# Cross-attention and gated feed-forward on 8 cores: fp32 projections of keys and two batches, weight sums on TensorE, full 128-row products, and new orders on every engine

## The chip, the cores and the metric

The kernel runs on all 8 cores of one Trainium2 chip. The 32 batches are split over the cores, four to a core, and no core talks to another. The metric is the device time of the slowest core in microseconds (us), the lower the better.

## The reference, cut to what matters

```python
def _layernorm(x, axis=-1, eps=1e-05): return (x - mean) / sqrt(var + eps)

# x: (32, 256, 256), y = ctx: (32, 77, 256), mask: (32, 77), all of it False
def _L0_xattn_ref(x, y, y_mask, W, b):
    x_proj = relu(einsum('bxd,ed->bxe', x, W) + b)
    y_proj = relu(einsum('byd,ed->bye', y, W) + b)
    scores = einsum('bxd,byd->bxy', x_proj, y_proj)
    scores = where(y_mask[:, None, :], -inf, scores)
    return einsum('bxy,byd->bxd', softmax(scores), y)

def _L0_ffn_ref(x, W_r, W_k, W_v, mu_r, mu_k):
    x_prev = x shifted by one token, the first row zero
    xr = mu_r * x + (1 - mu_r) * x_prev
    xk = mu_k * x + (1 - mu_k) * x_prev
    r = sigmoid(einsum('btc,dc->btd', xr, W_r))
    k = einsum('btc,dc->btd', xk, W_k)
    return r * einsum('btc,dc->btd', square(relu(k)), W_v)

x = x + _L0_xattn_ref(_layernorm(x), ctx, mask, W, b)
x = x + _L0_ffn_ref(_layernorm(x), W_r, W_k, W_v, mu_r, mu_k)
```

## The kernel before

A core holds 4 batches of 256 tokens; a batch is two tiles of 128 tokens. Each of the five engines has its list of steps written out by hand, and a step waits on semaphores for what it reads and for the bank it writes. The list is the order of the work: a step that waits holds up all that stands behind it on its engine. Steps are small functions named by what they do and take a batch `b` (0 to 3), and in the channel part a kind, K or R.

**Products.** A TensorE product of fp32 operands shows in the profile as two entries (x8 is four products). Most products avoid that: an operand `a` is split into `a_hi` (a cast to fp32r) and `a_lo = a - a_hi`, and three fp32r products `hi*hi`, `hi*lo` and `lo*hi` are added in PSUM (`parts3`, lines 700 to 702). The casts and subtractions are steps of ScalarE, VectorE and GpSimd: `inputs_high` and `inputs_low` for the transposed x (`xT`), `keys_high` and `keys_low` for the transposed keys (`yT`), `weight_high` and `weight_low`, `mix_high` and `mix_low`, `square_high` and `value_low` for the squared K. `PLAIN_K` names the batches whose channel K is computed in fp32 without parts.

**Attention.** The first layer norm isn't applied to x. `project_x` computes W x for a batch in three separate passes over four products each (HH, LH, HL, line 730), into a bank that a product of zeros with 512 columns has opened (line 725). `add_mean_bias` (line 737) adds minus the mean times the row sums of W, and the standard deviation times the bias, as a product over 6 partitions; `wb_rows` and `ms_rows` are these rows, made on ScalarE and GpSimd and turned by `transpose_wb` and `transpose_ms`. The row sums come from ScalarE, from a second copy of W (`w_nat`). `relu_u` and `relu_yp` move the projections to SBUF. `scores` adds a mask row (a bf16 product over one partition, line 765) and two fp32 products per tile (line 767). `greatest`, `scale_greatest` and `exponentials` make the softmax, whose factor is the inverse deviation `rstd1`; `transpose_prob`, `copy_probT` and `attend` (77 partitions) apply it, and `residual1` gives x1.

**Feed-forward.** `stats2`, `moments2`, `add_eps2` on VectorE and `spread2` on GpSimd give the second norm, `norm2` applies it, `transpose_z` turns the tiles. `scale_z` (ScalarE) and `add_before` (VectorE) form the mixes of a token with the one before. `channel_k` (line 814 in fp32), `relu_k`, the square, `channel_kv`, and `channel_r` with `tanh_r` follow, then `gate` and `residual2` on VectorE (line 591) or GpSimd (line 255), and the output leaves by SyncE, by batch, and for batch 3 by tile. All loads are issued by SyncE in one row, except the columns (`cols`) and the mask, which GpSimd issues.

Of the kernel before, what the change touches and what calls it, by code (L numbers as in the profile page):

```python
# [21 lines left out]
PAD = 96  # L22


PLAIN_K, PLAIN_R = (0, 2, 3), ()
SPLIT_NORM = (0, 2)
WARM = 10


def build_program():  # L30
# [8 lines left out]
    y_feat = dram("y_feat", [P, C, NB * K])  # L39
    w_in = dram("w_in", [4, P, C, D])  # L40
    columns = dram("columns", [P, 3, C])
    w_rows = dram("w_rows", [P, C, D])
    mask = dram("mask", [1, NB * K], U8)
# [3 lines left out]
    with es:  # L47
# [8 lines left out]
        zeros = sb("zeros", [P, 512], BF16)  # L56
        half, neg_half = sb("half", [P, T]), sb("neg_half", [P, T])
        w = sb("w", [P, 4, C, D])
        w_nat = sb("w_nat", [P, C, D])
        w_hi, w_lo = sb("w_hi", [P, 4, C, D], F32R), sb("w_lo", [P, 4, C, D], F32R)  # L60
        cols, rest_mu = sb("cols", [P, 3, C]), sb("rest_mu", [P, 2, C])
        mask_u8, mask_row = sb("mask_u8", [1, NB * K], U8), sb("mask_row", [1, NB * K], BF16)
        ones = sb("ones", [1, P], BF16)

# [3 lines left out]
        y = sb("y", [K, NB, D])  # L68
        yT = sb("yT", [P, C, NB * K])
        yT_hi, yT_lo = sb("yT_hi", [P, C, NB * K], F32R), sb("yT_lo", [P, C, NB * K], F32R)  # L70
        wb = sb("wb", [P, C, 2])
        wb_parts = sb("wb_parts", [P, C, PAD])
        wb_rows = sb("wb_rows", [ROWS, D], F32R)
        ms_parts = sb("ms_parts", [P, T, PAD])
        ms_rows = sb("ms_rows", [ROWS, NB, L], F32R)
# [8 lines left out]
        prob = sb("prob", [P, T, K])  # L84
        prob_sum, inv_sum = sb("prob_sum", [P, T]), sb("inv_sum", [P, T])
        probT = sb("probT", [K, T, P])
# [21 lines left out]
        yp_bank = [bank[4], bank[5]]  # L108
        wb_bank, ms_bank = bank[6], [bank[7], bank[6], bank[7], bank[6]]
        sc_bank = [bank[4], bank[5], bank[4], bank[5]]  # L110
        probT_bank = [bank[0], bank[1], bank[2], bank[3]]
# [7 lines left out]
        w_nat_loaded = sem("w_nat_loaded")  # L119
# [53 lines left out]
        def _(sp):  # L173
# [272 lines left out]
        def _(dve):  # L446
# [232 lines left out]
            for t in range(TB):  # L679
                gate(0, t)  # L680
# [262 lines left out]
```

## Time and profile before

| | us |
|---|---|
| median of 3 runs | 63.14 (62.64 to 64.08) |
| the profiled execution | 62.36 |
| its span, slowest core (core 3) | 60.7 |
| spans of the 8 cores | 58.2 to 60.7 |

The span runs from the first to the last instruction of a core; the profiled execution's time has 1.66 us more around it. All other numbers are read within the span of core 3 unless another core is named. The granted clock is TensorE's, as a share of 2.4 GHz: 1.00 is 2.4 and 0.50 is 1.2 GHz.

### The profile page before, as it was taken

What the parts mean: (1) busy time and instruction counts of PE and PEld (TensorE: products, weight loads), DVE (VectorE), ACT (ScalarE), POOL (GpSimd) and SP (SyncE); (2) the same over time, 40 slices, a digit from 0 to 9 for tenths busy, and PEclk for the clock granted to TensorE, in tenths of its full rate; (3) what the DMA queues carried; (4) which work ended last, traced back from release to release, by engine and by line L of the source; (5) the groups of instructions that cost most, each with busy time, mean ns of one, the idle gap of its engine ahead of it and who ended that gap; (6) DMA issues with size and microseconds to landing.
All of it is one profiled execution on the core that took longest, in us unless ns stands there. A gap on an engine that the chain in (4) does not pass through costs nothing.

```text
span 60.7 us, 1302 instructions; the slowest of 8 cores (58.2 to 60.7 us)
## 1 busy us (share of the span) xinstructions
PE 49.6 (82%) x304; PEld 40.9 (67%) x304; DVE 42.0 (69%) x121; ACT 30.2 (50%) x76; POOL 30.7 (51%) x51
## 2 busy tenths in 40 slices
PE   0899720799999999799997999997969999999300
PEld 0336510698878887577874789995949889998100
DVE  1420044772983929998698998989597799999830
ACT  0804008427531812623769997957638866940000
POOL 4949604987059187827320089877940070800800
PEclk9999999855999999999999999999999999999995
DMA  0785889999840000000000000000000000004444
GB/s 0 174 244 68 200 302 336 352 273 273 271 155 16 16 0 5 0 0 0 5 0 0 0 0 0 11 0 5 0 0 0 0 0 0 0 39 144 166 185 167
DMA packets 2895, 5.17 MB, mean 85 GB/s; under 512 B 379, under 2 KB 635, under 8 KB 2888
## 3 DMA queue, kind: packets, MB, share of 16 engines
q1 hardware_dynamic: 2824, 5.09, 27.6%
q8 instruction: 3, 0.05, 0.4%
q0 software_dynamic: 64, 0.00, 0.3%
q14 instruction: 4, 0.03, 0.2%
HBM read 4.04 MB, written 1.05 MB: 84 GB/s over the span
## 4 chain that ended last, share of the span: by engine, by line
PE 57%; DMA 12%; DVE 8%; issue 8%; ACT 3%; SPq 3%; DVEq 2%; POOL 2%; ACTq 0%; POOLq 0%
DMA yT<-y_feat 12%; PE bank L814 9%; PE bank L730 7%; PE bank L767 6%; PE bank L700 5%; PE bank L747 5%; PE bank L702 5%; PE bank L701 5%; PE bank L783 4%; PE bank L737 3%; DVE xn L545 2%; PE bank L775 2%; DVE exp_bias L513 2%; PE bank L797 2%; POOL rstd L243 2%
## 5 line engine op out<-in xcount | busy, mean ns | idle before, releaser
L259 POOL TENSOR_TENSOR mix_r_lo<-mix_r,mix_r_hi 128x512 fp32r<-128x512 f32 x3 | 3.8, 1271 | 8.1 <-DVE mix_r_hi L560 4.2
L474 DVE BATCH_NORM_STATS2 bn<-x 128x6 f32<-128x256 f32 x8 | 3.0, 418 | 5.7 <-DMA x<-x_tok 5.6
L814 PE MATMUL bank<-mix_k,w 128*128 128x256 f32 x24 | 5.6, 382 | 0.0
L767 PE MATMUL bank<-yp,xp 128*128 128x77 f32 x32 | 5.4, 290 | 0.0
L858 PE MATMUL bank<-zeros 128*128 128x512 bf16 x10 | 3.8, 560 | 1.7 <-POOL zeros L200 1.7
L214 POOL TENSOR_TENSOR xT_lo<-xT,xT_hi 128x512 fp32r<-128x512 f32 x3 | 3.8, 1273 | 2.3 <-DVE ve L485 2.3
L814 PEld LDWEIGHTS bank<-mix_k,w 128*128 128x128 f32 x24 | 4.4, 190 | 0.7 <-issue 0.2
L269 POOL TENSOR_TENSOR w_lo<-w,w_hi 128x512 fp32r<-128x512 f32 x3 | 4.2, 1402 | 1.3 <-DVE w_hi L460 1.3
L225 POOL TENSOR_TENSOR mv<-ve,half 128x2 f32<-128x2 f32 x4 | 2.8, 697 | 4.0 <-DVE ve L485 4.0
L265 POOL TENSOR_TENSOR k_lo<-k_act,k_hi 128x512 fp32r<-128x512 f32 x3 | 3.9, 1288 | 1.9 <-DVE k_act L569 1.9
L700 PE MATMUL bank<-w_hi,mix_r_hi 128*128 128x256 f32 x16 | 4.8, 297 | 0.0
L700 PE MATMUL bank<-w_hi,k_hi 128*128 128x256 f32 x16 | 4.7, 294 | 0.0
L371 ACT ACTIVATE mix_k<-bank,cols 128x256 f32<-128x256 f32 x8 | 3.4, 480 | 2.6 <-PE bank L797 2.6
L243 POOL TENSOR_TENSOR rstd<-ve,neg_half 128x2 f32<-128x2 f32 x4 | 3.1, 782 | 2.8 <-DVE ve L540 2.8
L701 PE MATMUL bank<-w_lo,k_hi 128*128 128x256 f32 x16 | 4.5, 281 | 0.0
L702 PE MATMUL bank<-w_hi,k_lo 128*128 128x256 f32 x16 | 4.5, 280 | 0.0
L702 PE MATMUL bank<-w_hi,mix_r_lo 128*128 128x256 f32 x16 | 4.5, 280 | 0.0
L701 PE MATMUL bank<-w_lo,mix_r_hi 128*128 128x256 f32 x16 | 4.5, 279 | 0.0
L767 PEld LDWEIGHTS bank<-yp,xp 128*128 128x128 f32 x32 | 4.2, 190 | 0.4
L338 ACT ACTIVATE xp<-bank 128x512 f32<-128x512 f32 x4 | 2.4, 593 | 4.0 <-PE bank L737 4.0
L545 DVE TENSOR_SCALAR xn<-x,mv,rstd 128x256 f32<-128x256 f32 x6 | 3.9, 675 | 0.7 <-POOL rstd L243 0.7
L783 PE MATMUL bank<-y,probT 77*128 77x256 f32 x16 | 4.1, 378 | 0.0
(110 smaller groups left out, 146.5 us busy)
## 6 DMA issues: line engine op xcount, KB each, us to landing
w<-w_in SPq DMA_DIRECT2D x4, 256.0 KB, 9.6
xT<-x_feat SPq DMA_DIRECT2D x4, 256.0 KB, 8.5
x<-x_tok SPq DMA_DIRECT2D x4, 256.0 KB, 8.6
out<-xp SPq DMA_DIRECT2D x3, 256.0 KB, 2.1
yT<-y_feat SPq DMA_DIRECT2D x1, 308.0 KB, 7.5
y<-y_tok SPq DMA_DIRECT2D x1, 308.0 KB
w_nat<-w_rows SPq DMA_DIRECT2D x1, 256.0 KB, 6.5
out<-xp SPq DMA_DIRECT2D x2, 128.0 KB, 2.0
```

The costliest lines, as they stand in the source:

```text
L214: pool.tensor_tensor(xT_lo[:, b], xT[:, b], xT_hi[:, b].bitcast(F32), ALU.subtract).then_inc(xT_lo_ready[b], 1)
L243: pool.tensor_tensor(rstd2[:, q], ve2[:, q], neg_half[:, q], ALU.pow).then_inc(rstd2_ready, 1)
L265: pool.tensor_tensor(k_lo[:, b], k_act[:, b], k_hi[:, b].bitcast(F32), ALU.subtract).then_inc(k_lo_ready[b], 1)
L269: pool.tensor_tensor(w_lo[:, m], w[:, m], w_hi[:, m].bitcast(F32), ALU.subtract).then_inc(w_lo_ready[m], 1)
L545: dve.tensor_scalar(xn2[:, g, :], x1[:, g, :], mv2[:, g, 0:1], rstd2[:, g:g + 1], ALU.subtract, ALU.mult).then_inc(xn2_ready[g], 1)
L700: pe.matmul(o, st_hi(c), mv_hi(c), start=(c == 0), stop=False)
L701: pe.matmul(o, st_hi(c), mv_lo(c), start=False, stop=False)
L702: i = pe.matmul(o, st_lo(c), mv_hi(c), start=False, stop=(c == chunks - 1))
L730: pe.matmul(u_bank[b][:, e * L:(e + 1) * L], kind[0][:, XP, c, e * P:(e + 1) * P], kind[1][:, b, c], start=False, stop=False)
L767: i = pe.matmul(o, xp[:, c, b * L + t * P:b * L + (t + 1) * P], yp[:, c, b * K:(b + 1) * K], start=False, stop=(c == C - 1))
L783: i = pe.matmul(by_tile(attn_bank[b])[:, t, :], probT[:, TB * b + t, :], y[:, b, :], start=True, stop=True)
L814: i = pe.matmul(o, w[:, WK, c, q], mix[K_][:, b, c], start=(c == 0), stop=(c == C - 1))
```

## The change

The transposed keys and x of batches 0 and 1 are projected in fp32, without parts (`PLAIN_X`), so `keys_high`, `keys_low` and `inputs_high` and `inputs_low` of these batches go. Batches 2 and 3 keep three products, interleaved chunk by chunk, and open their bank with the mean rows in place of the zeros. The row sums of W are a TensorE product with a tile of minus ones (`sum_weights`); the load of `w_rows` goes. Products that covered 6, 77 or 96 rows or columns now cover 128, with zeros in the rest. Columns and mask travel in one load with the keys. The mask rows of two batches are written by one bf16 product of 308 columns (`open_scores`) and the products of `scores` are added onto them. `PLAIN_K` loses batch 3. Steps move between engines: `weight_high`, cast of WV to ScalarE, `relu_u(0)`, `copy_probT(3)`, `scale_z(3)` and shifts to VectorE, `mix_high` of R of batch 0 to GpSimd, and further ones; second residuals are shared tile by tile by VectorE and GpSimd. The lists of all five engines are in a new order.

```diff
-PLAIN_K, PLAIN_R = (0, 2, 3), ()
+PLAIN_X, PLAIN_K, PLAIN_R = (0, 1), (0, 2), ()
+MEAN_LAST = (0, 1)
...
-            pool.dma_start(cols[:, :, :], columns).then_inc(cols_loaded, 16)
-            pool.dma_start(mask_u8[:, :], mask).then_inc(mask_loaded, 16)
+            pool.memset(minus_one[:, :], -1.0).then_inc(minus_one_ready, 1)
+            pool.memset(prob[:, :, K:], 0.0).then_inc(prob_pad_ready, 1)
...
+            def scale_z(b):
+                dve.wait_ge(zT_done, b + 1)
+                for i in (K_, R_):
+                    for c in range(C):
+                        dve.tensor_scalar(mix[i][:, b, c], zT_bank[b][:, c * L:(c + 1) * L], cols[:, MU_R + i, c:c + 1],
+                                          None, ALU.mult).then_inc(scaled_ready[b], 1)
...
+            def sum_weights():
+                pe.wait_ge(minus_one_ready, 1)
+                pe.wait_ge(w_loaded[XP], 16)
+                for e in range(C):
+                    for c in range(C):
+                        i = pe.matmul(wb_bank[:, D + e * P:D + (e + 1) * P], w[:, XP, c, e * P:(e + 1) * P], minus_one[:, :],
+                                      start=(c == 0), stop=(c == C - 1))
+                i.then_inc(w_sum_done, 1)
...
+            def project_x(b):
+                if b in PLAIN_X:
+                    pe.wait_ge(w_loaded[XP], 16)
+                    pe.wait_ge(xT_loaded[b], 16)
+                else:
+                    pe.wait_ge(w_lo_ready[XP], 1)
+                    pe.wait_ge(xT_lo_ready[b], 1)
+                mean_first = b not in MEAN_LAST
...
                 for e in range(C):
+                    o, q = u_bank[b][:, e * L:(e + 1) * L], slice(e * P, (e + 1) * P)
+                    if mean_first:
+                        pe.matmul(o, wb_rows[:, q], ms_rows[:, b, :], start=(e == 0), stop=False, skip_group_check=True)
                     for c in range(C):
-                        pe.matmul(u_bank[b][:, e * L:(e + 1) * L], kind[0][:, XP, c, e * P:(e + 1) * P], kind[1][:, b, c],
-                                  start=False, stop=False)
+                        if b in PLAIN_X:
+                            i = pe.matmul(o, w[:, XP, c, q], xT[:, b, c], start=(c == 0 and e == 0 and not mean_first), stop=(c == C - 1),
+                                          skip_group_check=True)
+                        else:
...
+            def project_y(e):
+                pe.wait_ge(w_loaded[XP], 16)
+                pe.wait_ge(yT_loaded, 16)
+                for c in range(C):
+                    i = pe.matmul(yp_bank[e][:, 0:NB * K], w[:, XP, c, e * P:(e + 1) * P], yT[:, c],
+                                  start=(c == 0), stop=(c == C - 1))
+                i.then_inc(yp_done, 1)
+
+            def open_scores(j):
+
+                pe.wait_ge(ones_ready, 1)
+                pe.wait_ge(mask_ready, TB)
+                pe.matmul(sc_bank[j][:, 0:2 * TB * K], ones[:, :], mask_row[:, 2 * j:2 * j + 2], start=True, stop=True)
...
                 for t in range(TB):
-                    o = sc_bank[b][:, t * K:(t + 1) * K]
-                    pe.matmul(o, ones[:, :], mask_row[:, b * K:(b + 1) * K], start=True, stop=False)
```

TensorE's head, before: the warm-up products, the projection of batch 0 in three passes, those of the keys, then batch 1.

```order
L858 MATMUL bank<-zeros 128x512 x10
L725 MATMUL bank<-zeros 128x512
L730 MATMUL bank<-xT_hi,w_hi 128x256 x4
L730 MATMUL bank<-xT_hi,w_lo 128x256 x4
L730 MATMUL bank<-xT_lo,w_hi 128x256 x4
L747 MATMUL bank<-yT_hi,w_hi 128x308 x4
L709 MATMUL bank<-ident,wb_parts 96x128 x2
L747 MATMUL bank<-yT_hi,w_lo 128x308 x4
L717 MATMUL bank<-ident,ms_parts 96x128 x2
L747 MATMUL bank<-yT_lo,w_hi 128x308 x4
```

The same place of TensorE after the change (`keys` is the packed load of keys, columns and mask).

```order
L892 MATMUL bank<-zeros 128x512 x10
L722 MATMUL bank<-minus_one,w 128x128 x4
L738 MATMUL bank<-ident,ms_parts 128x128 x2
L782 MATMUL bank<-keys,w 128x308 x4
L790 MATMUL bank<-mask_row,ones 128x308 x2
L730 MATMUL bank<-ident,wb_parts 128x128 x2
L760 MATMUL bank<-xT,w 128x256 x4
L774 MATMUL bank<-ms_rows,wb_rows 128x256 x2
```

The keys now stand ahead of batch 0, and the weight sums and mask rows are new there. The list of loads on SyncE before:

```order
L175 DMA w<-w_in 128x512
L176 DMA xT<-x_feat 128x512
L177 DMA x<-x_tok 128x512
L178 DMA w_nat<-w_rows 128x512
L179 DMA yT<-y_feat 128x616
L180 DMA xT<-x_feat 128x512
L181 DMA x<-x_tok 128x512
```

And after:

```order
L187 DMA x<-x_tok 128x512
L188 DMA w<-w_in 128x512
L189 DMA keys<-keys_in 128x699
L190 DMA x<-x_tok 128x512
L191 DMA x<-x_tok 128x512
L192 DMA xT<-x_feat 128x512
L193 DMA xT<-x_feat 128x512
```

The first transposed x went from second to sixth place, the keys from fifth to third; w (WK) and w (WV) stand ninth and tenth now, x and xT of batch 3 eleventh and twelfth, WR thirteenth and y last. GpSimd before, from the third norm step to the second value-low step of the feed-forward part:

```order
L259 TENSOR_TENSOR mix_r_lo<-mix_r,mix_r_hi 128x512
L259 TENSOR_TENSOR mix_k_lo<-mix_k,mix_k_hi 128x512
L259 TENSOR_TENSOR mix_r_lo<-mix_r,mix_r_hi 128x512
L243 TENSOR_TENSOR rstd<-ve,neg_half 128x2
L249 TENSOR_SCALAR shift<-mv 128x1
L251 TENSOR_TENSOR shift<-shift,rstd 128x1
L265 TENSOR_TENSOR k_lo<-k_act,k_hi 128x512
```

And after:

```order
L253 TENSOR_TENSOR rstd<-ve,neg_half 128x2 x3
L257 CAST mix_r_hi<-mix_r 128x512
L266 TENSOR_TENSOR mix_r_lo<-mix_r,mix_r_hi 128x512
L266 TENSOR_TENSOR mix_k_lo<-mix_k,mix_k_hi 128x512
L266 TENSOR_TENSOR mix_r_lo<-mix_r,mix_r_hi 128x512
L253 TENSOR_TENSOR rstd<-ve,neg_half 128x2
L272 TENSOR_TENSOR k_lo<-k_act,k_hi 128x512 x2
```

The norm step of batch 2 went ahead of the mixes, a cast came in, and the shifts left for VectorE.

## Rows read from the trace of the kernel before

**Rows 1.** The first page: busy time of engines; clock and GB/s in 40 slices.

```profile
PE 49.6 (82%) x304; PEld 40.9 (67%) x304; DVE 42.0 (69%) x121; ACT 30.2 (50%) x76; POOL 30.7 (51%) x51
...
PEclk9999999855999999999999999999999999999995
...
GB/s 0 174 244 68 200 302 336 352 273 273 271 155 16 16 0 5 0 0 0 5 0 0 0 0 0 11 0 5 0 0 0 0 0 0 0 39 144 166 185 167
```

**Rows 2.** The cores: span, mean granted clock of TensorE.

```profile
core 3: 60.7 us, clock 0.961
core 4: 58.2 us, clock 0.993
```

**Rows 3.** Windows: stretch, length, busy PE, PEld, DVE, ACT, POOL, clock, DMA.

```profile
14.70:56.70 42.00, 40.12 (x266) 34.51 (x265) 35.60 (x103) 25.21 (x63) 20.27 (x29) 1.00 0.09 30
25.00:58.20 33.20, 30.15 (x202) 26.35 (x201) 29.55 (x80) 20.64 (x49) 15.47 (x17) 1.00 0.05 17
```

**Rows 4.** Timeline of TensorE: start, duration, instruction, idle time before it.

```profile
11.08 0.91 PE L747 MATMUL bank<-yT_hi,w_hi 128*128 128x308 f32 x4 [3.09 <-DVE yT_hi L469]
...
14.79 0.94 PE L730 MATMUL bank<-xT_hi,w_hi 128*128 128x256 f32 x4
```

**Rows 5.** Timeline of TensorE, core 4.

```profile
12.66 0.82 PE L730 MATMUL bank<-xT_hi,w_hi 128*128 128x256 f32 x4
```

**Rows 6.** Timelines of VectorE and ScalarE: what waited for the third, sixth, seventh load.

```profile
8.39 0.75 DVE L474 BATCH_NORM_STATS2 bn<-x 128x6 f32<-128x256 f32 x2 [3.92 <-DMA x<-x_tok]
...
11.34 0.63 ACT L316 ACTIVATE xT_hi<-xT 128x512 fp32r<-128x512 f32 x1 [0.89 <-DMA xT<-x_feat]
...
12.20 0.75 DVE L474 BATCH_NORM_STATS2 bn<-x 128x6 f32<-128x256 f32 x2 [0.36 <-DMA x<-x_tok]
```

**Rows 7.** The chain that ended last: start, time until the next piece, what.

```profile
17.52 0.14 PE bank L765
17.66 0.60 PE bank L767 x4
...
18.99 0.43 PE bank L737 x2
19.42 0.32 PE bank L725
...
25.41 1.11 PE bank L730 x8
...
30.30 0.45 PE bank L797 x4
...
36.51 0.22 PE bank L775 x2
...
47.25 3.45 PE bank L814 x16
...
55.32 0.12 PE bank L701
```

**Rows 8.** Timelines of VectorE and GpSimd around 20 and 23 us.

```profile
19.89 0.16 DVE L513 TENSOR_TENSOR exp_bias<-neg_max,rstd 128x2 f32<-128x2 f32 x1
...
22.68 1.27 POOL L269 TENSOR_TENSOR w_lo<-w,w_hi 128x512 fp32r<-128x512 f32 x1
22.77 1.20 DVE L513 TENSOR_TENSOR exp_bias<-neg_max,rstd 128x2 f32<-128x2 f32 x1
```

**Rows 9.** Timelines of VectorE and GpSimd at the end.

```profile
54.74 0.74 DVE L591 TENSOR_TENSOR xp<-th,x 128x256 f32<-128x256 f32 x2
...
56.29 1.26 POOL L255 TENSOR_TENSOR xp<-th,x 128x512 f32<-128x512 f32 x1 [3.35 <-DVE th L585]
...
57.07 1.11 DVE L591 TENSOR_TENSOR xp<-th,x 128x256 f32<-128x256 f32 x2
```

**Rows 10.** Window of core 5, columns as in rows 3.

```profile
17.50:24.50 7.00, 7.00 (x31) 6.15 (x30) 3.30 (x14) 2.66 (x10) 5.23 (x11) 0.52 0.03 6
```

More of the change, by code:

```diff
@@ L38, in build_program @@
     y_tok = dram("y_tok", [K, NB, D])
-    y_feat = dram("y_feat", [P, C, NB * K])
+    keys_in = dram("keys_in", [P, KEYS])
     w_in = dram("w_in", [4, P, C, D])
-    columns = dram("columns", [P, 3, C])
-    w_rows = dram("w_rows", [P, C, D])
-    mask = dram("mask", [1, NB * K], U8)
     out = dram("out", [NB, P, TB, D], kind="ExternalOutput")
@@ L307, in weight_sums @@
             def weight_sums():
-                act.wait_ge(w_nat_loaded, 16)
-                for c in range(C):
-                    act.activation(xn2[:, c, :], w_nat[:, c, :], ACT.Copy, scale=-1.0,
-                                   accum_out=wb[:, c, 0:1]).then_inc(wb_ready, 1)
+                act.wait_ge(w_sum_done, 1)
+                act.activation(wb[:, :, 0], wb_bank[:, D:].rearrange("p (c n) -> p c n", c=C)[:, :, 0], ACT.Copy).then_inc(wb_ready, 1)
             def inputs_high(b):
@@ L752, in scores @@
+            def open_scores(j):
+                pe.wait_ge(ones_ready, 1)
+                pe.wait_ge(mask_ready, TB)
+                pe.matmul(sc_bank[j][:, 0:2 * TB * K], ones[:, :], mask_row[:, 2 * j:2 * j + 2], start=True, stop=True)
             def scores(b):
-                if b < 2:
-                    for e in range(C):
-                        pe.wait_ge(yp_ready[e], 1)
-                else:
+                for e in range(C):
+                    pe.wait_ge(yp_ready[e], 1)
+                if b >= 2:
@@ L926 @@
         tokens, keys = x[own].reshape(T * P, D), ctx[own]
+        keys_in = np.zeros((P, KEYS), dtype=np.float32)
+        keys_in[:, 0:YT] = keys.reshape(NB * K, C, P).transpose(2, 1, 0).reshape(P, YT)
+        keys_in[:, YT:YT + COLS] = columns.reshape(P, COLS)
+        keys_in[0, YT + COLS:] = np.ascontiguousarray(mask[own][[0, 2, 1, 3]]).reshape(-1).view(np.float32)
         in_maps.append({
@@ L930 @@
             "y_tok": np.ascontiguousarray(keys.transpose(1, 0, 2)),
-            "y_feat": np.ascontiguousarray(keys.reshape(NB * K, C, P).transpose(2, 1, 0)),
+            "keys_in": keys_in,
             "w_in": np.ascontiguousarray(w_in),
-            "columns": np.ascontiguousarray(columns),
-            "mask": np.ascontiguousarray(mask[own].reshape(1, NB * K)),
-            "w_rows": np.ascontiguousarray(np.asarray(L0_xattn_W).reshape(C, P, D).transpose(1, 0, 2)),
         })
```

449 lines of the change are left out of this document (221 added, 228 removed).

## The prediction

> **What bounds the kernel now.** I read the first page, then the cores, the windows, the timelines of the engines and the chain of waits, which gives the time a piece holds the path. TensorE is busy 82% of the span, VectorE 69% [rows 1]. From 14.7 to 56.7 us TensorE is idle for only 1.9 us [rows 3], so between head and tail its own work sets the end. Three things lie around this. In the head TensorE waits 3.09 us for the split keys and starts batch 1 at 14.79 us on core 3, at 12.66 on core 4 [rows 4, 5]: the clock stood at its lower level (1.2 GHz) just then on core 3 and never fell on core 4, whose span is 58.2 against 60.7 us [rows 1, 2]. VectorE is the second engine: 29.55 of 33.2 us busy from 25 us on [rows 3]. In the tail VectorE and GpSimd add a residual at the same time, and that pair takes 1.11 us [rows 9].
>
> The profiled execution took 62.36 us, 1.66 over its span; the median is 63.14. I subtract from the median.
>
> **The head.** Now x of batch 0 and the weights load first, then the packed keys. Batch 0 goes fp32, without high and low parts, so TensorE needs only the transposed x, whose load is now the sixth, as that of batch 1 was. That sixth landed at 11.34 us [rows 6]. Ahead of it and with it stand 1630 KiB instead of 1588 (five of 256 and one of 350, against five of 256 and one of 308), 42 KiB more, and the seventh load, of 256 KiB, landed 0.86 us behind the sixth: 0.15 us more, 11.5 us. Before that the weight sums, key projections, mask and transposes must be through. The third load landed at 8.39 [rows 6]; the keys are third now and 94 KiB more, so I take 8.6 to 8.7. Their projections are 4 fp32 products of 308 columns. Eight fp32 products of 256 columns took 3.45 us, 0.431 each [rows 7]; for 308 columns that is 0.52, 2.1 us for four, and 4.1 at the lower clock: done at 10.8 or 12.8. So batch 0 starts at 11.5, ends 1.72 later (4 x 0.431), plus 0.43 for its mean rows and 0.22 for a transpose pair: batch 1 starts at 13.9, 0.9 us earlier than on core 3 and 1.2 later than on core 4. With the slower clock in the key projections it would be 15.1. I take **0.3 us gained**, ends -1.2 and 0.9. VectorE loses the casts of keys and inputs, which hid beside this. The weight sums on TensorE (4 fp32 products of 128 columns; a score product takes two entries of 0.15 us each [rows 7], so 8 x 0.15 = 1.2) fill time in which it waited; ScalarE loses the load of w_rows and two sums for them. If keys came at 7 us, they would not be covered and cost 0.5.
>
> **TensorE's work from there.** Each term is read from the chain, where a piece lasts until the next [rows 7].
> - The mask product per tile goes: 8 x 0.14 = 1.1 us. The two products of 308 columns in their place stand in the head, in time spent waiting for xT.
> - The zeroing product ahead of each projection goes: 0.32 us in the chain for one, of which I count 0.25 since the first product behind it was waited for too; three are in this part, 0.75.
> - In batches 2 and 3 the three passes are interleaved as in the later layers. A product then costs 0.12 (0.117 over a row of twelve) instead of 1.11 / 8 = 0.139: 24 x 0.022 = 0.5 us.
> - The mean rows: 0.43 for a pair at 6 partitions, 0.215 each, against 0.117 to 0.139 for the same 256 columns at 128 partitions. With 128 rows, 6 of them gain 0.076 to 0.098 each, at worst nothing: 0.4, ends 0 and 0.6. The Trainium skill ("TensorEngine Tiling (Array Packing)", Key Properties) says that changing the tiling mode drains TensorE, which would give the upper end; if a drain is no part of it, the lower.
> - The 77-row products grow to 128 rows: 0.22 for a pair of 77-column transposes, 0.45 for four of 128 columns, so 0.11 either way: no change.
> - Channel K of batch 3 goes from 4 x 0.431 = 1.72 to 12 x 0.117 = 1.40: 0.3. Its cost is one more cast on ScalarE and one subtraction of 1.27 us on GpSimd.
> - Batch 1 goes from three passes (12 x 0.139 = 1.67) to fp32 (1.72): nothing.
>
> Sum: 1.1 + 0.75 + 0.5 + 0.4 + 0.3 = 3.05, taken as **3.0 us**, ends 2.3 and 3.4.
>
> **The moved steps.** On VectorE from the first residual on: off it go a second-residual tile, a normalised tile, two casts and the low part of WV, about 2.1 us (0.34 to 0.37 for a tile of SBUF, 0.4 for a cast, 0.6 for a 128x512 subtraction); onto it come four scale steps of 256 columns (at most 0.40 each, as its other PSUM readers), a copy of probT, value low of batch 2 and two shifts, about 2.8 us. So it gains 0.7 us of work where it idled 3.65 [rows 3]: covered. Walking the four queues with the same durations, I find TensorE waiting behind relu of batch 3, then for normalised tiles of batch 1, for the first mix of K, and for the transposed batch 2 (which stands ahead of attend of batch 3): about 2.2 us in all against 1.9 now: **0.3 us lost**, ends 0 and 2. Scale and add of batch 3 on VectorE stand ahead of gate and value low of batch 2; channel KV of batch 2 waits behind them. On GpSimd the high part of mix R of batch 0 stands ahead of four low parts: no row has this cast at 128x512; between 0.3 (the small casts) and 1.27 (the subtraction of the same size), and I take the latter. It delays channel R of batch 0 at most until transposed batch 2 and attend 3 are done anyway. ScalarE now waits for three of the last loads (WV, xT of batch 3, WR) ahead of relu and exponentials; counted on at 0.9 us a load they land at about 15, 17 and 18 us, and are due at 17, 18.5 and 21. y is now last and due at 21; the loads of before were over in the slice that ends at 18.2 us [rows 1].
>
> **The tail.** The last residual pair took 1.11 us for two tiles, where a pair took 0.74 alone [rows 9]. Now VectorE does only the last, GpSimd the other, which it can start when the first half is gated: **0.5 us gained**, ends 0 and 0.7. Outputs and their last transfers stay.
>
> **Sum:** 0.3 + 3.0 - 0.3 + 0.5 = 3.5 us; 63.14 - 3.5 = 59.6 us, 5.5% faster. 2% (1.26 us) is about what a measurement of this kernel can tell from no change.
>
> **Rivals.**
> 1. *VectorE and GpSimd block each other and VectorE becomes the bound.* For it: the same 128x2 operation took 0.16 us, and 1.20 us while GpSimd ran a subtraction [rows 8]. Seven such stretches of VectorE behind 25 us or just ahead are longer than their like by 4.7 us together. VectorE's own work from the first residual is about 26.2 us by the unblocked durations. If it starts at 21.9, keeps those 4.7 and its present 3.65 us of idling, it ends at 56.4 instead of 58.2: a gain of 1.8, 61.3 us. Against it: most of what comes onto VectorE reads PSUM, and such operations stood beside GpSimd unchanged. The Trainium skill ("SBUF — State Buffer", Who interferes with whom) says that an operation of VectorE with two SBUF inputs contends with a GpSimd operation that reads SBUF, and one with at most one such input, outside the two-port modes, doesn't; by that the moved scale and copy steps are safe and the square, value low and residuals are not. The pair of 0.16 and 1.20 agrees.
> 2. *The clock stays up.* Core 4 shows what a core without a lower stretch makes: 2.5 us less than core 3 [rows 2]. In the head TensorE waited 3.09 us before the clock fell on core 3; now it waits in pieces of at most about 1.5. If the slowest core keeps half of that 2.5 to 5 us of half clock: 59.6 - 2.0 = 57.6.
> 3. *The gain is lost to landings.* VectorE's statistics of batch 3 now stand ahead of the first maximum. If x of batch 3 lands where the last landed, that maximum comes no earlier than now, and each further wait follows from it: only 0.7 us is left, 62.4.
> 4. *Slower.* One core stood at the lower clock for nearly 7 us in one stretch (mean 0.52 over 7 us [rows 10]), where TensorE did half its work: about 3.3 us. If the new pauses of TensorE between the projections and channel K bring one such stretch more, and another behind it, on the slowest core, it costs 5 us net of idling: 64.6. It decides from about 3.5 us lost, 7 us more at the lower clock than now.
>
> **How the numbers follow.** Forecast 0.50 (58.4 to 60.8), rival 1 0.20, rival 2 0.16, rival 3 0.09, rival 4 0.05. The range reaches over rivals 2 and 1, 57.2 to 61.7, and leaves out 3 and 4 and the fringe. Within 2% lie rival 3 and a quarter of rival 1; over 2% slower only rival 4 and a little of what isn't named. Faster 0.80, same 0.14, slower 0.06.
>
> **What would show it.** Batch 0's fp32 products start at about 11.5 us and take 1.72; a pair of mean rows takes under 0.3; score products of a batch take 1.2 instead of 1.47; TensorE idles 2 to 2.5 us between 14 and its end, which comes at 53 to 54 us on the slowest core; the last residual takes under 0.5. Wrong would be: a key projection behind 12.5 us, VectorE busy over 95% from 22 us on with short operations over 1 us, or TensorE at the lower clock behind 25 us on most cores.

## Result and the profile after

The changed kernel takes 57.58 us (median of 4 runs, 57.17 to 57.67) and the kernel before, on the same chip, 63.34 (4 runs, 62.64 to 64.08): ratio 0.914, 95% interval 0.904 to 0.924. The forecast was 59.6 with a range of 57.2 to 61.7. The range holds the time, but the time is 2.0 us below the forecast and lies on rival 2, the clock that stays up (57.6).

The busy time of the engines and TensorE's granted clock in 40 slices, from the page of the changed kernel; they answer to [rows 1]:

```profile
PE 45.0 (83%) x294; PEld 38.0 (70%) x294; DVE 39.5 (73%) x122; ACT 30.9 (57%) x74; POOL 24.1 (44%) x47
...
PEclk9999999999999999999999999999999999999999
```

The cores of that execution, against [rows 2]:

```profile
core 0: 54.7 us, clock 1.000
...
core 4: 53.5 us, clock 1.000
```

Two gains must be told apart here. All eight cores stand at the full clock, where in [rows 2] they did not; and a core at the full clock is faster too, 53.5 to 54.7 us against 58.2. To separate them I took every run whose record lists all cores: 36 of the kernel before, made beside the experiments, and 8 of the changed one. Where a core's mean clock is 0.99 or more I count its span as one at full clock.

| | before | changed |
|---|---|---|
| time, median | 63.0 | 57.5 |
| core spans at full clock | 49 of 288 | 60 of 64 |
| their median span | 58.0 | 54.05 |
| median of the slowest span | 61.35 | 54.75 |
| median time outside the slowest span | 1.66 | 2.62 |

So the edits save 58.0 - 54.05 = **3.95 us** of work and waits at the full clock. The slowest core stood 61.35 - 58.0 = 3.35 us over that level and now stands 0.7 over it: **2.65 us** from the clock and the spread of the cores. Outside the span **0.96 us** is lost. 3.95 + 2.65 - 0.96 = 5.64, against 5.5 between the two medians. The two sessions of the changed kernel have full-clock medians of 54.25 and 53.8 us, so a full-clock span is known to some 0.4 us.

**The head.** TensorE on core 0, the slowest, from the last warm-up products to batch 2; it answers to [rows 4]:

```profile
5.42 1.05 PE L722 MATMUL bank<-minus_one,w 128*128 128x128 f32 x8
6.93 0.41 PE L738 MATMUL bank<-ident,ms_parts 128*128 128x128 f32 x2 [0.45 <-POOL ms_parts L247]
9.10 2.31 PE L782 MATMUL bank<-keys,w 128*128 128x308 f32 x8 [1.76 <-DMA keys<-keys_in]
...
11.98 1.89 PE L760 MATMUL bank<-xT,w 128*128 128x256 f32 x8
13.52 0.59 PE L774 MATMUL bank<-ms_rows,wb_rows 128*128 128x256 f32 x2
13.95 0.38 PE L738 MATMUL bank<-ident,ms_parts 128*128 128x128 f32 x2
14.17 1.89 PE L760 MATMUL bank<-xT,w 128*128 128x256 f32 x8
...
16.12 1.01 PE L801 MATMUL bank<-yp,xp 128*128 128x77 f32 x8
16.93 0.48 PE L774 MATMUL bank<-ms_rows,wb_rows 128*128 128x256 f32 x2
17.25 0.28 PE L757 MATMUL bank<-ms_rows,wb_rows 128*128 128x256 f32 x1
...
18.91 1.01 PE L801 MATMUL bank<-yp,xp 128*128 128x77 f32 x8
```

Read starts, not durations, since the products overlap. The pause of 3.09 us ahead of the keys has become one of 1.76, and cores 1, 3, 4 and 7 have none there. Eight score entries last 16.93 - 16.12 = 0.81 us to the next piece. Batch 1 starts at 14.17 on this core and between 12.80 and 13.71 on the other seven.

**The body.** Window of core 0 from batch 1's start to TensorE's end; the columns are those of [rows 3]. On core 4 of the kernel before, at full clock, the same stretch runs from 12.66 us [rows 5] to the end of TensorE's last product:

```profile
14.17:51.50 37.33, 35.04 (x252) 31.70 (x250) 32.39 (x98) 25.76 (x62) 16.29 (x20) 1.00 0.13 41
```

```profile
12.66:56.00 43.34, 39.72 (x266) 34.27 (x265) 37.31 (x107) 25.27 (x64) 22.58 (x32) 1.00 0.14 45
```

The second window runs to 56 us, but that TensorE ends at 54.1 (its last product starts at 53.86 and lasts 0.28), so the stretch is 41.5 us with 39.7 busy, 1.8 idle. Now it is 37.3 with 35.0 busy, 2.3 idle. TensorE's work fell by 4.7 us and its idling rose by 0.5.

The idling isn't spread evenly. On core 0 TensorE idles 0.3 us from 14.17 to 22 us, 1.85 from there to 32 (0.55 for exponentials, 0.99 for the first mix of K) and 0.14 behind that. The chain of waits (start, time until the next piece, what) shows what the later waits go back to. Between 14 and 21 us it now runs over VectorE and ScalarE:

```profile
15.84 0.61 DVE w_lo L578
...
16.49 0.49 DVE bn L476 x2
...
17.64 0.14 DVE neg_max L505
...
18.69 0.42 ACT prob L350 x2
...
19.18 0.64 ACT xT_hi L316
...
20.52 0.32 DVE neg_max L505
```

Statistics, maxima, exponentials and the high parts of xT stand in one another's way there, and TensorE, though almost always busy, no longer sets the end of that stage. This matters for the first experiment.

**The tail.** VectorE at the end, answering to [rows 9]:

```profile
51.58 0.42 DVE L606 SCALAR_TENSOR_TENSOR th<-th,bank 128x256 f32<-128x256 f32 x1 [0.28 <-PE bank L714]
52.10 0.42 DVE L612 TENSOR_TENSOR xp<-th,x 128x256 f32<-128x256 f32 x1
```

And GpSimd beside it, adding the other half of the last batch:

```profile
51.44 0.72 POOL L262 TENSOR_TENSOR xp<-th,x 128x256 f32<-128x256 f32 x1 [0.28 <-DVE th L606]
```

The last residual is 0.42 us where the pair took 1.11. From TensorE's end to the span's end it is 54.7 - 51.5 = 3.2 us, against 58.2 - 54.1 = 4.1 on core 4 before.

### The profile page after: what moved, and what is told of

Its sections match the earlier page's. It is cut to its first block, busy times and chain, and to the rows that moved or that the text cites. A ratio compares the mean times of both kernels' runs of the same rounds, so it can differ in the third digit from the quotient of the medians.

```text
span 54.3 us, 1262 instructions; the slowest of 8 cores (53.5 to 54.7 us)
## 1 busy us (share of the span) xinstructions
PE 45.0 (83%) x294; PEld 38.0 (70%) x294; DVE 39.5 (73%) x122; ACT 30.9 (57%) x74; POOL 24.1 (44%) x47
## 4 chain that ended last, share of the span: by engine, by line
PE 55%; DMA 12%; issue 9%; DVE 8%; ACT 7%; SPq 1%; DVEq 0%; ACTq 0%
DMA keys<-keys_in 12%; PE bank L712 9%; PE bank L714 9%; PE bank L713 9%; PE bank L848 7%; PE bank L817 5%; PE bank L782 4%; PE bank L831 3%; PE bank L760 3%; ACT prob L350 3%; PE bank L810 2%; ACT mix_r L372 1%; ACT xT_hi L316 1%; ACT mix_k L372 1%; DVE mix_k L558 1%
## 5 line engine op out<-in xcount | busy, mean ns | idle before, releaser
L848 PE MATMUL bank<-mix_k,w 128*128 128x256 f32 x16 | 3.9, 384 | 1.0 <-DVE mix_k L558 1.0
L801 PE MATMUL bank<-yp,xp 128*128 128x77 f32 x32 | 4.2, 274 | 0.4 <-ACT xp L338 0.4
L524 DVE SCALAR_TENSOR_TENSOR x<-bank,inv_sum,x 128x256 f32<-128x256 f32 x8 | 3.5, 479 | 1.4 <-PE bank L817 1.4
L262 POOL TENSOR_TENSOR xp<-th,x 128x256 f32<-128x256 f32 x3 | 2.3, 753 | 4.8 <-DVE th L606 4.8
L817 PE MATMUL bank<-y,probT 128*128 128x256 f32 x16 | 4.1, 390 | 0.0
L276 POOL TENSOR_TENSOR w_lo<-w,w_hi 128x512 fp32r<-128x512 f32 x2 | 2.5, 1266 | 3.2 <-ACT w_hi L394 3.2
L848 PEld LDWEIGHTS bank<-mix_k,w 128*128 128x128 f32 x16 | 2.9, 190 | 1.5 <-issue 1.2
L381 ACT ACTIVATE x<-bank 128x512 f32<-128x512 f32 x4 | 2.4, 592 | 2.7 <-PE bank L714 2.7
L350 ACT ACTIVATE prob<-bank,exp_bias,rstd 128x77 f32<-128x77 f32 x8 | 3.3, 418 | 0.9 <-DVE exp_bias L513 0.8
L760 PE MATMUL bank<-xT,w 128*128 128x256 f32 x16 | 3.8, 379 | 0.0
```

Of the source, the lines that this page charges most:

```text
L350: act.activation(prob[:, g, 0:K], sc_tile(b, t), ACT.Exp, scale=rstd1[:, g:g + 1], bias=exp_bias[:, g:g + 1], accum_out=prob_sum[:, g:g + ...
L524: dve.scalar_tensor_tensor(x1[:, g, :], by_tile(attn_bank[b])[:, g % TB, :], inv_sum[:, g:g + 1], x[:, g, :], ALU.mult, ALU.add).then_inc( ...
L760: i = pe.matmul(o, w[:, XP, c, q], xT[:, b, c], start=(c == 0 and e == 0 and not mean_first), stop=(c == C - 1), skip_group_check=True)
L801: i = pe.matmul(sc_tile(b, t), xp[:, c, b * L + t * P:b * L + (t + 1) * P], yp[:, c, b * K:(b + 1) * K], start=False, stop=(c == C - 1), s ...
L817: i = pe.matmul(by_tile(attn_bank[b])[:, t, :], probT[:, TB * b + t, :], y[:, b, :], start=True, stop=True)
L848: i = pe.matmul(o, w[:, WK, c, q], mix[K_][:, b, c], start=(c == 0), stop=(c == C - 1))
```

## The experiments

Times are medians with lowest and highest; a ratio stands where an interval could be given. "Full-clock span" is the median defined above, with the number of core spans below 0.98 behind it.

| kernel | time, us | ratio to before | full-clock span | below 0.98 |
|---|---|---|---|---|
| before (36 runs) | 63.0 | | 58.0 | 216 of 288 |
| changed (8 runs) | 57.5 | 0.914 [0.904, 0.924] | 54.05 | 0 of 64 |
| e1 mask per tile | 57.45 (57.17-59.52) | 0.911 [0.897, 0.926] | 55.3 | 1 of 32 |
| e2 six rows | 59.46 (58.07-60.33) | 0.929 [0.893, 0.964] | 54.9 | 5 of 32 |
| e3 before, filled head | 62.54 (61.99-65.23) | | 58.2 | 19 of 40 |
| e4 before, no zeroing | 64.16 (63.03-67.02) | | 57.7 (one core) | 32 of 40 |
| e5 changed again | 57.39 (56.55-57.63) | 0.908 [0.881, 0.934] | 53.8 | 0 of 32 |
| e6 before, 128 rows | 61.67 (60.37-62.70) | | 57.8 | 24 of 40 |
| e7 changed, 77 rows | 57.39 (57.18-57.69) | 0.915 [0.904, 0.926] | 53.8 | 0 of 32 |
| e8 changed, keys first | 61.27 (61.09-62.57) | 0.975 [0.967, 0.983] | 55.25 (2 cores) | 30 of 32 |
| e9 changed, filled pause | 57.04 (56.94-57.52) | | 55.05 | 0 of 32 |
| e10 keys first, pause | 62.36 (62.10-63.09) | | 56.35 | 40 of 48 |
| e11 changed, zeroing | 57.26 (56.63-59.65) | | 54.7 | 6 of 48 |
| e12 changed, two more | 57.25 (56.88-57.57) | 0.921 [0.911, 0.931] | 54.0 | 0 of 48 |

**e1: the mask product per tile.**

```diff
 for t in range(TB):
+    pe.matmul(sc_tile(b, t), ones[:, :], mask_row[:, 2 * (b % 2) + b // 2, t], start=True, stop=False, ...)
     for c in range(C):
...
-open_scores(0)
-open_scores(1)
```

> The changed kernel, with the bf16 mask product over one partition put back ahead of each tile's score products, and the two wide mask products of the head taken out. Theory A: a product over one partition costs the products behind it too, so that a batch's scores went from 1.47 to 0.81 us by its removal; then this kernel shows 1.4 to 1.5 us a batch, 2.4 to 2.8 us more TensorE work and some 2 us more time than the changed kernel (ratio to the kernel before 0.94 to 0.955). Rival B: the mask product costs its own 0.14 us a tile only, and the score products got faster for another cause (the order, the width of the operands); then a batch takes 1.1 us and the time is under 1 us above the changed kernel's (ratio 0.92 to 0.93).

TensorE on core 0:

```profile
15.17 0.20 PE L803 MATMUL bank<-mask_row,ones 1*128 1x77 bf16 x1
15.31 0.67 PE L805 MATMUL bank<-yp,xp 128*128 128x77 f32 x4
15.91 0.20 PE L803 MATMUL bank<-mask_row,ones 1*128 1x77 bf16 x1
16.04 0.67 PE L805 MATMUL bank<-yp,xp 128*128 128x77 f32 x4
16.51 0.49 PE L774 MATMUL bank<-ms_rows,wb_rows 128*128 128x256 f32 x2
```

A batch takes 16.51 - 15.17 = 1.34 us, against 0.81 without the mask products. The product over one partition lasts 0.14 to the next, but the four entries behind it take 0.60 when another one-partition product follows, instead of 0.405. So one such product costs 0.27 to 0.33 us, about twice what its own step in the chain shows (0.14 [rows 7]), and eight of them 2.1 to 2.6. The window from batch 1's start to TensorE's end, core 0 of this kernel, gives the same (columns of [rows 3]):

```profile
13.13:51.97 38.84, 37.15 (x260) 32.93 (x258) 32.62 (x98) 25.60 (x62) 16.32 (x21) 1.00 0.12 37
```

It is 37.15 - 35.04 = 2.1 us more work. The stretch grows by 1.5 only (38.84 against 37.33), since TensorE's idle time there falls from 2.3 to 1.7: the rest of the work hides in the waits that VectorE and ScalarE set. The full-clock span grows by 55.3 - 54.05 = 1.25. The prediction's 1.1 came close to that by a wrong working: it priced the product too low and all of it as path. The two medians of the time alone (57.45 and 57.5) show no difference at all; this kernel does not have the 0.96 us outside the span, and that hid it.

**e2: the mean rows over 6 partitions.**

```diff
-pe.matmul(o, wb_rows[:, q], ms_rows[:, b, :], ...)
+pe.matmul(o, wb_rows[0:ROWS, q], ms_rows[0:ROWS, b, :], ...)
```

> The changed kernel, with the mean rows multiplied over 6 partitions again instead of 128 (all other steps as changed). Theory A: a product over 6 partitions takes 0.215 us against 0.125 for one over 128, so 8 of them cost 0.7 us of TensorE, 0.4 to 0.7 us of time: ratio to the kernel before 0.92 to 0.926. Rival B: the pair took 0.43 us before because of what stood ahead and behind; then the pair stays at 0.25 us and the time doesn't change (0.914).

TensorE on core 0: batch 0 with its mean rows, the start of batch 1, and batch 2 with its mean rows inside, up to the next scores:

```profile
10.81 1.89 PE L760 MATMUL bank<-xT,w 128*128 128x256 f32 x8
12.64 0.50 PE L774 MATMUL bank<-ms_rows,wb_rows 6*128 6x256 f32 x2
13.06 0.44 PE L738 MATMUL bank<-ident,ms_parts 128*128 128x128 f32 x2
13.34 1.89 PE L760 MATMUL bank<-xT,w 128*128 128x256 f32 x8
...
16.57 0.28 PE L757 MATMUL bank<-ms_rows,wb_rows 6*128 6x256 f32 x1
...
17.68 0.38 PE L757 MATMUL bank<-ms_rows,wb_rows 6*128 6x256 f32 x1
18.80 1.01 PE L801 MATMUL bank<-yp,xp 128*128 128x77 f32 x8
```

From batch 0 to batch 1 it is 13.34 - 10.81 = 2.53 us, in the changed kernel 14.17 - 11.98 = 2.19: the pair costs 0.34 more, though the pair's own step to the next piece is the same in both (0.42 and 0.43). With 128 rows the pair starts 1.54 us behind the batch's first product, with 6 rows 1.83, so the loss lies ahead of it. Batch 2 takes 18.80 - 16.57 = 2.23 us against 18.91 - 17.25 = 1.66, so a single such product between full ones costs 0.28. In all, TensorE is busy 36.1 us from batch 1's start to its end (cores 2, 4 and 7, at full clock), 1.0 more than in the changed kernel; batch 0's pair lies ahead of that. The full-clock span grows by 54.9 - 54.05 = 0.85, and 5 of 32 core spans are below 0.98. The Trainium skill ("TensorEngine Tiling (Array Packing)", Key Properties) says that a change of the tiling mode drains TensorE. Both experiments fit that: the loss falls on the products around the narrow one. What the mean rows cost in the kernel before, e6 shows.

**e6 and e7: the 128-row edits by themselves.** e6 gives the kernel before 128 rows in the mean rows, transposes and attention; e7 takes the changed kernel back to 77 rows in transposes and attention alone.

```diff
-PAD = 96
+PAD = 128
-wb_rows = sb("wb_rows", [ROWS, D], F32R)
+wb_rows = sb("wb_rows", [P, D], F32R)
```

> The kernel before, with one part of the change alone: all products over 6, 77 or 96 rows or columns widened to 128 with zeros (mean rows, weight rows, softmax transposes, attend). Theory A: narrow products are among what TensorE did before its clock fell, and they cost more themselves; then well under the 43 of 56 core runs of before show a mean clock under 0.98 (I say under half), a pair of mean rows takes 0.25 to 0.3 instead of 0.43 us, and the time falls by 1.5 to 3 us (ratio 0.95 to 0.975). Rival B: the clock depends on the pauses alone; then as many cores as before are under 0.98 and the time falls by 0.3 to 0.6 us (ratio 0.99 to 0.995).

```diff
-i = pe.transpose(probT_bank[b][:, t * P:(t + 1) * P], prob[:, TB * b + t, :], ident[:, :])
+i = pe.transpose(probT_bank[b][0:K, t * P:(t + 1) * P], prob[:, TB * b + t, 0:K], ident[:, :])
```

> The changed kernel, with softmax transposes and attend over 77 columns and rows again. Theory A (narrow products go before falls of the clock): some cores of this kernel come under 0.98, as 5 of 32 did with the mean rows at 6; at the full clock the spans stay at 54.3 to 54.6 us, since a pair of transposes took 0.22 us at either width. Rival B (pauses alone): no core under 0.98, time as the changed kernel's.

77 rows or 128 make no difference (57.39 both): that step of the prediction holds. So what e6 saves on TensorE is the mean rows and their transposes. Its window from batch 1's start to TensorE's end, core 3 at full clock:

```profile
12.46:53.31 40.85, 38.80 (x266) 34.09 (x265) 35.62 (x104) 25.33 (x64) 21.62 (x32) 1.00 0.13 43
```

That is 39.72 - 38.80 = **0.9 us** less work than core 4 of the kernel before, where the prediction had 0.4, from 0 to 0.6. By the distances between starts, three of the four pairs cost 0.24 to 0.29 us more over 6 partitions; ahead of the last scores the gain turned into a wait. The full-clock span moves from 58.0 to 57.8 only.

The median of the time is 1.8 us under the 63.49 of the kernel before on that chip (60.37 to 62.70 against 62.60 to 64.40). Most of it is the clock, but not because falls became much rarer: 24 of 40 core spans are below 0.98, against 37 of 56 of the kernel before on the same chip. They were shallower (mean clock over all spans 0.974 against 0.966). Whether the 6-partition products bring falls about is not shown: e2, which has them, has 5 of 32 spans below 0.98, and e11, which has none, 6 of 48.

**e3 and e4: the head of the kernel before.** e3 puts ten zero products into its pause of 3 us; e4 drops the zeroing products.

```diff
+for _ in range(FILLERS):
+    pe.matmul(bank[1][:, :], zeros[:, 0:P], zeros[:, :], start=True, stop=True)
```

> The kernel before, with ten zero products of 512 columns on TensorE in the pause between batch 0's projection and the keys (their result is thrown away). Theory A: TensorE's pause in the head let its clock fall on most cores; filled, the clock stays at 1.00 in the head on all or nearly all of them, the spans come near to core 4's 58.2 us, and the time falls by 1.5 to 2.5 us (ratio 0.96 to 0.975). Rival B: the clock falls anyway, later, as on cores 2, 5 and 6; then the mean clocks stay at 0.94 to 0.96 and the ratio at 0.99 to 1.01.

```diff
-if kind is HH:
-    pe.matmul(u_bank[b][:, :], zeros[:, 0:P], zeros[:, :], start=True, stop=False)
```

> The kernel before, with only the zeroing product of 512 columns ahead of each of the four projections taken out (the first product of the bank starts it instead). By the prediction's term it gives 0.25 us for each of three batches, 0.75 us: ratio 0.985 to 0.99. Rival: the zeroing hid behind loads of weights or waits; then ratio 0.995 to 1.005 and the time until the first high product of batch 1 to 3 shrinks by under 0.1 us.

e3 has fewer falls of the clock (19 of 40 core spans below 0.98, against 43 of 56 of the kernel before on that chip). In its profiled execution one core falls between 10 and 16 us where four of before did, but cores 1, 4 and 6 fall to 0.50 between 28 and 38 us. The time is 0.8 us lower and the ranges overlap, so the pause is a part of the cause of the falls and not the whole of it.

The time of e4 does not measure the zeroing: 32 of 40 core spans are below 0.98 and one only is at the full clock, and the clock cost more than the 0.75 us looked for; that the missing products left TensorE stopping longer is a guess. Its trace does measure it. Five cores are at full clock from batch 1's start on, this is core 5:

```profile
13.78:54.53 40.75, 39.22 (x264) 33.95 (x262) 35.18 (x103) 25.32 (x63) 20.44 (x30) 1.00 0.10 34
```

39.72 - 39.22 = **0.5 us** for the three products, where the prediction had 0.75.

**e11: the zeroing products in the changed kernel.**

```diff
+pe.matmul(u_bank[b][:, :], zeros[:, 0:P], zeros[:, :], start=True, stop=False, skip_group_check=True)
```

> The changed kernel with the zeroing product of the kernel before put back ahead of each of the four projections. The prediction's term: 0.25 us each, 0.75 us for the three behind the head, so 58.3 us. Rival: it overlaps with waits for operands (two of the four stand in the head or behind a wait for mean rows) and costs 0.25 or less, within 57.4 to 57.8 us.

```profile
14.55 0.38 PE L751 MATMUL bank<-zeros 128*128 128x512 bf16 x1
14.77 1.89 PE L761 MATMUL bank<-xT,w 128*128 128x256 f32 x8
```

The one ahead of batch 1 costs 0.22 us, and so does that of batch 0. Behind batch 1's start two more stand, yet TensorE's stretch takes 37.1 us on cores 3, 4 and 5 and 37.4 on core 6, no more than in the changed kernel (37.3 to 37.5 on cores 0, 1, 4 and 6). So the 0.65 by which the full-clock span grows (54.7 - 54.05), little more than its uncertainty, lies in the head and does not confirm the prediction's term. The median of the time shows none of it (57.26), because here too the time outside the span is 1.5 us and not 2.6.

**e5, e8, e9, e10: an order that should have been faster.** On core 0 the keys land late. e8 loads weights and keys first, e5 is the changed kernel once more beside it.

```diff
-sp.dma_start(x[:, tiles(0)], x_tok[0]).then_inc(x_loaded[0], 16)
 sp.dma_start(w[:, XP], w_in[XP]).then_inc(w_loaded[XP], 16)
 sp.dma_start(keys[:, :], keys_in).then_inc(yT_loaded, 16)
+sp.dma_start(x[:, tiles(0)], x_tok[0]).then_inc(x_loaded[0], 16)
+sp.dma_start(xT[:, 0], x_feat[0]).then_inc(xT_loaded[0], 16)
```

> The changed kernel as it is, once more, beside the next three on one chip. It stands as their measure. Both theories: about 57.6 us, cores at the full clock with spans near 54.3 us, no core's mean clock under 0.98.

> The changed kernel with another order of loads (weights, keys, x of batch 0, transposed x of batch 0, then x of batches 1 and 2, transposed x of 1) and the steps of the head moved to suit: keys are projected before the mean rows are turned. Theory A: the landing of the keys (7.0 us behind their issue, 12.8% of the chain) sets the head; with keys second and transposed x fourth, batch 0 starts at 9.5 us instead of 11 to 12, batch 1 at about 12.2 instead of 12.8 to 14.2, and the time falls by 0.5 to 1.2 us against the changed kernel. Rival B: the head isn't what the later part waits for, since the maximum of batch 0 stands behind x of batch 3 on VectorE; then batch 1 starts earlier and the time stays within 0.3 us.

Batch 0 starts at 9.4 to 10.5 us on the eight cores, against 10.6 to 12.0 in the changed kernel, and yet the time is 61.27. Core 4 of e8, windows of TensorE alone (length, busy, granted clock):

```profile
6.00:10.00 4.00, 4.00 (x19) 1.00 1.04 306
10.00:12.00 2.00, 2.00 (x11) 0.97 0.97 251
12.00:52.00 40.00, 38.09 (x235) 0.81 0.11 35
```

The clock goes to 0.81 near 12 us and stays there to the end. That is neither of the two levels (1.2 and 2.4 GHz) between which the kernel before moved in falls of a few us. In this execution all eight cores did it, in the next one six: two cores of one die were at 1.0 (spans 56.5 and 54.0) while the other two were at 0.84 in the mean. The kernel before may have met the same level once: in one of its 36 runs, without a trace, the four cores of one die had mean clocks of 0.82 to 0.90 and the time was 65.35. The Trainium skill ("TensorE: Matmul & The Clock Gate", Seeing it yourself) describes a peak-current limit that takes a whole die to 13/16 of the clock once a third core of that die runs dense products, and says that it depends on the data and that zeros don't trip it. The value agrees (13/16 is 0.8125, the window shows 0.81); that the whole die goes down does not agree with those two cores. Nor does dense work on all cores suffice: the changed kernel keeps 1.00 on eight cores, with TensorE busy 35.0 of 37.3 us on core 0.

What differs, then? In e8 TensorE ran from its first product to behind batch 0 without a pause on seven cores, and with one of 0.20 us on core 2. e9 fills the changed kernel's pause with eight zero products, e10 puts a pause into e8.

```diff
 transpose_ms(0)
+for _ in range(8):
+    pe.matmul(bank[0][:, :], zeros[:, 0:P], zeros[:, :], start=True, stop=True)
 project_y(0)
```

> Eight products of the zero tile fill the pause of 1.76 us that TensorE has in the changed kernel ahead of the key projections. With the keys loaded first, that pause was gone, every core went to a granted clock of 0.81 from about 11 to 12 us on and kept it to the end, and the time was 61.3 us. Theory A (work of TensorE without a pause from its start to the batch projections is what the level of 0.81 follows on, whatever the work is): the same here, clock about 0.84 on all cores, 61 to 62 us. Theory B (the cause lies in the other order of loads or in the real products, not in the missing pause): clock 1.0 as in the changed kernel, 57.4 to 57.7 us.

```diff
 pe.wait_ge(w_loaded[XP], 16)
+pe.wait_ge(x_loaded[1], 16)
 pe.wait_ge(yT_loaded, 16)
```

> The kernel with the keys loaded first, with one wait more: the key projections also wait for x of batch 1, so that TensorE stands still for 0.7 to 1 us ahead of them. All loads keep the order that gave 61.3 us. Theory A (the missing pause is the cause): the clock is back at 1.0 on most cores and the time 57.0 to 57.6 us. Theory B (the order of loads is): clock 0.84 again, 61 to 62 us. If a pause of this length is too short for A, the two read alike, and the filled pause of the changed kernel decides.

e9, the same windows, core 3:

```profile
6.00:10.00 4.00, 4.00 (x21) 1.00 0.90 277
10.00:12.00 2.00, 2.00 (x10) 1.00 0.98 246
12.00:52.00 40.00, 37.71 (x266) 1.00 0.17 54
```

As busy as e8 in each window, and the clock is 1.00 throughout. So theory A in its plain form fell: on a core, a TensorE without a pause is not enough. That holds for real products too, since core 1 of the changed kernel ran from the warm-up to behind batch 1 at 1.00 without a pause over 0.05 us. But the test is weaker than it was meant to be: in e9 only cores 0, 3, 6 and 7 had no pause, the others 0.30 to 0.78 us ahead of the transposes of the mean rows. e10 has e8's order of loads and no stretch at 0.81 on any core, so theory B fell too: the order alone is not enough either. What is left is real products on all eight cores at once, with e8's order of loads or without it. That would fit what the Trainium skill says of several cores and of the data, but no run here separates these, and the cause of the level stays open.

e10 showed another thing. Its wait was to last under 1 us; the load it waits for landed at 9.2 us on core 6 and at 11.5 on core 1:

```profile
11.54 4.31 PE L783 MATMUL bank<-keys,w 128*128 128x308 f32 x8 [4.83 <-DMA x<-x_tok]
```

```profile
9.18 2.31 PE L783 MATMUL bank<-keys,w 128*128 128x308 f32 x8 [1.59 <-DMA x<-x_tok]
```

Behind a pause of 4.83 us the key projections took 4.31 us, at the lower level (1.2 GHz); behind one of 1.59 they took 2.31. Of the other six cores, with pauses of 2.2 to 3.5 us, five had mean clocks of 0.57 to 0.61 in their key projections, and core 4 stayed at 1.00 behind 3.36. The changed kernel, with at most 1.76, fell on no core. Core 1's span is 60.6 and core 6's 56.1 us. That is the mechanism of rival 4, made on purpose, and 4.5 us is its price, lateness of the load included.

**e12: the time outside the span.** Outside the longest span the changed kernel has 2.4 to 3.0 us in its 8 runs, the kernel before 1.6 to 1.7. The instruction queue of the changed kernel and then of e9 (packets, MB, share of the span):

```profile
q8 instruction: 2, 0.03, 0.3%
```

```profile
q8 instruction: 3, 0.05, 0.3%
```

```diff
+for _ in range(2):
+    pe.matmul(bank[0][:, :], zeros[:, 0:P], zeros[:, :], start=True, stop=True)
```

> The changed kernel with two products of the zero tile more ahead of the key projections, 0.43 us of TensorE in a stretch where it waits for the keys or for x. The time outside the longest span was 2.4 to 3.0 us in the changed kernel and in its repeat, and 1.5 to 1.7 us in the kernel before and in most variants; the profile lists 2 packets of the instruction queue q8 where it was long, 3 where it was short. Theory A (the time outside the span hangs on how the instruction stream falls into the packets, so a stream that is longer by two products gets the third packet and the short time): outside 1.6 us, spans as in the changed kernel (54.6 to 54.9), 56.2 to 56.5 us, the fastest of all. Theory B (it belongs to the changed order, or to the length of the spans, since the kernel with eight such products had spans of 55.3 us): outside 2.4 to 3.0 us, 57.4 to 57.8 us.

It still shows 2 packets and 2.4 to 3.1 us, so the step "two products more give the third packet" was wrong, and the test did not separate the theories. The link itself holds in every kernel whose cores agree: with 3 packets on all cores of the profiled execution (before, e1, e3, e4, e6, e9 to e11) 1.5 to 1.7 us in every run, with 2 on all (changed, e2, e5, e7, e12) 1.8 to 3.1. e8 is mixed, 2 on four cores and 3 on the other four, its slowest core among them, with 1.5 to 1.7 us. e11 has 3 and only the four zeroing products more, so it is neither the order nor the length of the spans. What happens in that microsecond is not in the trace, which begins with the first instruction; this stays open. No kernel here beats the changed one by more than a measurement tells: e9 is at 57.04, on another chip than the changed kernel's 57.39, and its full-clock span is 1.0 us longer.

## Why the prediction was right, and where it was not

*Head: 0.3 us gained, ends -1.2 and 0.9.* Batch 0 was to start at 11.5 and starts at 10.6 to 12.0; batch 1 at 13.9 and starts at 12.8 to 14.2. Against core 4 of before (12.66 [rows 5]) that is 0.1 to 1.5 lost, against core 3 (14.79 [rows 4]) 0.6 to 2.0 gained. The working was sound, the keys landed near 9 us on the slowest core (estimate 8.6 to 8.7).

*TensorE's work: 3.0 us.* **This is the term that was mis-sized: it fell by 4.7.** The mask products of the scores gave 2.1 us instead of 1.1 (e1), the mean rows 0.9 instead of 0.4 (e6), the zeroing 0.5 instead of 0.75 (e4). Interleaving and channel K of batch 3 were taken from rows of 0.118 to 0.12 us a product, and products start 0.11 to 0.12 apart now; neither was run alone. With their 0.8 the sum is 4.3, and 0.4 of the 4.7 is not accounted for. The failed step is the reading of a narrow product's price from its own piece in the chain, 0.14 us for a mask product and 0.43 for a pair of mean rows: that shows neither what the piece behind loses nor what the one ahead does. Two of the prediction's signs missed by it: the scores of a batch take 0.81 us and not 1.2, and TensorE ends at 51.5 and not at 53 to 54. A third missed the other way: a pair of mean rows was to take under 0.3 and its own piece still lasts 0.43 and 0.32 us in batches 0 and 1.

*Moved steps: 0.3 lost.* TensorE idles 2.3 us on core 0, in the 2 to 2.5 foretold, 0.5 more than before. GpSimd's cast of mix R took 0.61 us, near the middle of 0.3 and 1.27.

*Tail: 0.5 gained, ends 0 and 0.7.* The residual is 0.42 as foretold, the gain 0.9 on core 0 and 0.7 to 0.8 on the others, whose tail is 3.3 to 3.4.

*The clock.* The forecast subtracted 3.5 us from the median of before and so left the falls as they were; their absence was rival 2 with a chance of 0.16 and 2.0 us. It came, at 2.65 us with the spread of the cores. Its reason, shorter pauses in the head, is borne out in part: the filled pause of e3 brings 43 of 56 low spans down to 19 of 40, and the pauses that e10 makes bring 40 of 48 where the changed kernel has none of 64. But e3 still has falls around 30 us, so what else keeps the clock up in the changed kernel stays open. That the time, 57.58, is the number of rival 2 is in part luck: rival 2 was 3.5 and 2.0 us, and what came was 3.95 and 2.65, less 0.96 outside the span that nobody forecast.

*Rival 1, VectorE as the bound, did not come.* The two engines still hold each other up:

```profile
45.18 1.26 DVE L574 TENSOR_TENSOR k_lo<-k_act,k_hi 128x512 fp32r<-128x512 f32 x1
46.36 0.41 DVE L612 TENSOR_TENSOR xp<-th,x 128x256 f32<-128x256 f32 x1
46.70 0.68 DVE L564 TENSOR_TENSOR mix_r_lo<-mix_r,mix_r_hi 128x512 fp32r<-128x512 f32 x1
```

```profile
45.14 0.75 POOL L262 TENSOR_TENSOR xp<-th,x 128x256 f32<-128x256 f32 x1
```

The first took 1.26 us while GpSimd added a residual beside it, the third 0.68 with GpSimd idle. But VectorE is busy 27.2 of 32 us from 22 on, and TensorE's idle time from 22 us to its end is 2.0 us on core 0, against 1.6 on core 4 before. *Rival 3, landings,* did not come: the chain between 20 and 32 us holds no wait for a load. *Rival 4* came in no run of the changed kernel; e10 shows that it was real.

Taken together, the sum at the full clock was to be 3.5 and was 3.95: a body about 1.5 larger (1.7 of work, less 0.2 of idling), a tail 0.2 to 0.4 larger, and a head that lost where the forecast had a small gain, since the forecast took its head against a core whose clock had fallen. The median gained 2.65 more by the clock and gave 0.96 back outside the span.

## What to carry to other kernels

A product over one or a few partitions between full ones is to be priced by undoing it, or by the distance between the starts of the products around it, and not by its own piece in the chain; where it can be merged or padded to 128 rows, do so. Where several cores spend time at a lower clock, forecast the work at the full clock and the clock as two terms, and ask of each edit what it does to TensorE's pauses. Read spans and time apart: a microsecond outside the span hid an edit worth 1.25 us here. And where a run's time is spoilt by the clock, its trace may still hold cores at full clock whose busy time answers the question (e4, e6).

## What the runs showed of the hardware that I had not expected

- A third level of TensorE's clock, 0.81 from about 12 us to the end, on all eight cores in the trace of e8 (30 of its 32 core spans have mean clocks of 0.825 to 0.851) and in no profile of another kernel; the time was 3.9 us over that of e5 beside it.
- One-partition mask products cost 0.27 to 0.33 us each among fp32 score products. A pair of 6-partition mean rows costs 0.24 to 0.34 us more than one over 128 partitions, and its own piece in the chain need not show it (0.42 against 0.43).
- 0.4 to 1.3 us more outside the span, by the medians, for kernels whose instruction queue q8 shows 2 packets on all cores and not 3.
- The same load landed at 9.2 us on one core and at 11.5 on another of the same execution (e10).
